# Histogram of a four-layer graph network: one-hot rows of seven tiles by one instruction, and more work inside the histogram's block

## The chip, the cores and the metric

The kernel runs on one core of one Trainium2 chip. The metric is the device time of one execution in microseconds (us), the median over the runs shown. Engines are named as in the profile: PE is TensorE (its weight loads are PEld), DVE is VectorE, ACT is ScalarE, POOL is GpSimd, and SP only issues transfers and waits.

## The reference

Four graph layers run one after another over 100,000 nodes of 64 values and 50,000 edges, each with a residual and a layer norm. The part that matters here is what they all build on: `src` and `dst` are arbitrary node numbers, and each layer sums messages per node.

```python
edge_index = jnp.stack([src, dst])
x = _layernorm(x + _L0_gnn_ref(x, ..., edge_index, edge_type_200), axis=-1)
x = _layernorm(x + _L1_gnn_ref(x, edge_index, ..., 4), axis=-1)
x = _layernorm(x + _L2_gnn_ref(x, edge_index, edge_weight, L2_gnn_W, L2_gnn_bias), axis=-1)
x = _layernorm(x + _L3_gnn_ref(x, edge_index, ...), axis=-1)
...
# inside each layer: messages of edges are added up at their node
jax.ops.segment_sum(msgs, head_ids, num_segments=N_ENTITIES)
```

So the kernel sorts the edges by node in its first stages and needs, for every node, how many edges it has and at which row of the sorted edges they end.

## The kernel before

The program is a row of blocks. A block gives each engine its own list of instructions, and the next block begins when all engines have come to the end of theirs. The first blocks load the edge lists, sort two lists of 50,176 keys on DVE (`order_keys`) and read the sorted keys back (`read_keys`). Then come three blocks that this case is about; after them `round_weights`, `edge_fields` and the layers proper, which take the rest of the 12.5 ms.

**histogram** counts, for `k = 0` (source) and `k = 1` (target), how often each node number occurs. A number is split in a low digit (256 values) and a high digit (392 values). The 50,176 edges lie as 392 tiles of 128. For each tile and each `k`, DVE makes a one-hot row of 256 (L212) and one of 392 (L214) per edge, in fp16, by comparing `t.iota` (0, 1, 2, ... in fp16) with the digit, a scalar per partition in fp32. PE multiplies the two (L255), two matmuls of 128 x 392 per tile and `k`, and sums all tiles in PSUM. Four slots of one-hots lie between DVE and PE, with the semaphores `ready` and `used`. When all tiles are counted, a chain of small steps turns the counts into the tables `ends`, `in_degree` and `last_in`, for both `k` together: copies (L220), prefix sums over PE and DVE (L223 to L234), transposes (L271) and copies (L238), then three stores by SP (L278 to L280).

In the same block POOL issues 300 of 392 indirect gathers (L292, `payload_rows`): each fetches one payload row of 8 values for each of 128 partitions, by indices in the SBUF tensor `t.place`. Nobody in this block waits for them.

**weights** is the next block. SP loads `x_ends`, the first two pieces of x, 41 small weights (L903) and the other 14 pieces of x (L906). POOL issues the other 92 gathers and waits for all 392 (`t.got_s`). ACT widens x by one column, the `ends`, and writes it as the table `xe`: 16 pieces, each two copies (L986, L987) and a store (L989), with two buffers. DVE prepares the weights (L911 to L955). At the very end ACT takes the tanh of the relation scores (L994), PE multiplies it (L975) and DVE copies the result (L960); in ACT's list this stands behind the whole copy of x.

```python
            act.wait_ge(pe_done, 3)
            for m in range(2):
                ins = nc.scalar.activation(th[:, m, :], ps[:, 1 + m, 0:R], ACT.Tanh)
```

**round_weights** (`chain_tail`, L2304) follows. The table `xe` is first read in the block `edge_scores`, the payload rows in `edge_fields`.

The second set of 392 gathers by L292 (`k = 1`) is issued much later, 250 of them under the first hop of the attention (`heads`, L1422 and L1478), the rest after it. The attention's last hop computes its messages by L1437 and L1442, four instructions of each in a row with no wait between them:

```python
for h in range(H):
    ins = nc.vector.scalar_tensor_tensor(head(msg[:, u % 2], h), head(msg[:, u % 2], h), 1.0,
                                         t.att_e[:, h, at].unsqueeze(2).to_broadcast([P, CT, D]), ALU.mult, ALU.mult)
```

Of the kernel before, what the change touches and what calls it, by code (L numbers as in the profile page):

```python
# [173 lines left out]
def histogram(nc, t, lo, hi):  # L174


    with ExitStack() as ctx:  # L177
# [3 lines left out]
        def sem(name):  # L181
            return ctx.enter_context(semaphore(nc, name))

        SLOTS = 4
        oh = sb("onehots", [P, SLOTS, 2, BLK + NBLK], F16)
# [6 lines left out]
        ready = sem("onehots_ready")  # L192
        used = sem("onehots_used")
        zero = sem("hist_zero")
        chain = sem("hist_chain")
        pe = sem("hist_pe")
        stored = sem("hist_stored")
        block = ctx.enter_context(nc.Block())

        @block.gpsimd  # L200
        def _(pool):
            payload_rows(nc, t, t.raw, 0, range(EARLY), t.got_s)

        @block.vector
        def _(dve):
            nc.vector.memset(zeros[:], 0.0).then_inc(zero, 1)
            @repeat(dve, TILES // SLOTS)
            def _(i):
                for u in range(SLOTS):
                    wait(dve, used, i * SLOTS + u + 3 - SLOTS)  # L210
                    for k in range(2):
                        nc.vector.tensor_scalar(oh[:, u, k, 0:BLK], t.iota[:, 0:BLK],  # L212
                                                lo[:, k, bass.ds(i * SLOTS + u, 1)], None, ALU.is_equal)
                        last = nc.vector.tensor_scalar(oh[:, u, k, BLK:], t.iota[:],  # L214
                                                       hi[:, k, bass.ds(i * SLOTS + u, 1)], None, ALU.is_equal)
                    last.then_inc(ready, 1)
            dve.wait_ge(used, TILES + 2)
            c = Chain(dve, chain)
            for k in range(2):
                c.link(nc.vector.tensor_copy(cnt[:, k, :, :], ps[:, 2 * k:2 * k + 2, 0:NBLK]))  # L220
            for k in range(2):
                dve.wait_ge(pe, 2 * k + 1)
# [4 lines left out]
                dve.wait_ge(pe, 2 * k + 2)  # L227
# [7 lines left out]
            for k in range(3):  # L235
                for g in range(4):
                    dve.wait_ge(pe, 4 + 4 * k + g + 1)
                    c.link(nc.vector.tensor_copy(t.turned[:, k, g, :], ps[0:Q, 4 + g, 0:BLK]))  # L238

        @block.tensor  # L240
        def _(pe_):
            pe_.wait_ge(zero, 1)
            for k in range(2):
                for m in range(2):

                    ins = nc.tensor.matmul(ps[:, 2 * k + m, 0:NBLK], zeros[:, 0:P], zeros[:],
                                           start=True, stop=False, skip_group_check=True)
                ins.then_inc(used, 1)
            @repeat(pe_, TILES // SLOTS)
            def _(i):  # L250
                for u in range(SLOTS):
                    pe_.wait_ge(ready, i * SLOTS + u + 1)
                    for k in range(2):
                        for m in range(2):
                            ins = nc.tensor.matmul(ps[:, 2 * k + m, 0:NBLK], oh[:, u, k, m * P:(m + 1) * P],  # L255
                                                   oh[:, u, k, BLK:], start=False, stop=False, skip_group_check=True)
                    ins.then_inc(used, 1)
            for k in range(2):
                pe_.wait_ge(chain, [2, 4][k])
                for m in range(2):  # L260
                    ins = nc.tensor.matmul(ps[:, 5, 0:NBLK], t.ones[:], cnt[:, k, m, :], start=m == 0, stop=m == 1)
                ins.then_inc(pe, 1)
                pe_.wait_ge(chain, [2, 14][k])
                nc.tensor.matmul(ps[:, 6, 0:NBLK], t.beforef[:], cnt[:, k, 0, :], start=True, stop=True)
                nc.tensor.matmul(ps[:, 7, 0:NBLK], t.ones[:], cnt[:, k, 0, :], start=True, stop=False)
                nc.tensor.matmul(ps[:, 7, 0:NBLK], t.beforef[:], cnt[:, k, 1, :], start=False, stop=True).then_inc(pe, 1)
            for k, source in enumerate((node[:, 0], cnt[:, 1], node[:, 1])):
                for g in range(4):
                    pe_.wait_ge(chain, 26 if k == 0 else 26 + 4 * (k - 1) + g + 1)
                    for m in range(2):  # L270
                        ins = nc.tensor.transpose(ps[0:Q, 4 + g, m * P:(m + 1) * P],  # L271
                                                  source[:, m, g * Q:(g + 1) * Q], t.ident[:])
                    ins.then_inc(pe, 1)

        @block.sync
        def _(sp):
            sp.wait_ge(chain, 38)
            sp.dma_start(t.ends.rearrange("(g q a) o -> q g (a o)", g=4, q=Q), t.turned[:, 0, :, :]).then_inc(stored, 16)  # L278
# [5 lines left out]
EARLY = 300  # L284
# [234 lines left out]
def sort_edges(nc, ctx, t, w):  # L519

    with ExitStack() as ctx2:
# [13 lines left out]
        histogram(nc, t, lo, hi)  # L535
# [281 lines left out]
def weights(nc, ctx, t, w):  # L817
# [24 lines left out]
    with ExitStack() as c2:  # L842
# [15 lines left out]
        XC = 16  # L858
        narrow, wide = tmp("x_narrow", [P, 2, J // XC, D]), tmp("x_wide", [P, 2, J // XC, D + 1])
        ends = tmp("x_ends", [P, J])  # L860
        x_in, x_out = ([sem(f"{n}{u}") for u in range(2)] for n in ("x_in", "x_out"))
        x_wide, ends_in = sem("x_wide"), sem("x_ends_in")

        def part(table, m):
            return table.rearrange("(p j) w -> p j w", p=P)[:, m * (J // XC):(m + 1) * (J // XC), :]

# [24 lines left out]
        @block.gpsimd  # L891
        def _(pool):
            payload_rows(nc, t, t.raw, 0, range(EARLY, TILES), t.got_s)
            pool.wait_ge(t.got_s, 16 * TILES)

        @block.sync
        def _(sp):
            sp.dma_start(ends[:], t.ends.rearrange("(p j) o -> p (j o)", p=P)).then_inc(ends_in, 16)
            for m in range(2):
                sp.dma_start(narrow[:, m % 2], part(w["x"], m)).then_inc(x_in[m % 2], 16)  # L900
# [3 lines left out]
            for m in range(2, XC):  # L904
                sp.wait_ge(x_wide, m - 1)
                sp.dma_start(narrow[:, m % 2], part(w["x"], m)).then_inc(x_in[m % 2], 16)  # L906
# [73 lines left out]
        def _(act):  # L980
            act.wait_ge(ends_in, 16)
            for m in range(XC):
                act.wait_ge(x_in[m % 2], 16 * (m // 2 + 1))
                if m >= 2:
                    act.wait_ge(x_out[m % 2], 16 * (m // 2))
                nc.scalar.copy(wide[:, m % 2, :, D], ends[:, m * (J // XC):(m + 1) * (J // XC)])  # L986
                nc.scalar.copy(wide[:, m % 2, :, 0:D], narrow[:, m % 2]).then_inc(x_wide, 1)  # L987
                act.wait_ge(x_wide, m + 1)
                act.dma_start(part(t.xe, m), wide[:, m % 2]).then_inc(x_out[m % 2], 16)  # L989
            for u in range(2):  # L990
                act.wait_ge(x_out[u], 16 * XC // 2)
# [2074 lines left out]
```

## Time and profile before

| | us |
|---|---|
| median of 3 runs (lowest, highest) | 12554.07 (12519.73, 12554.91) |
| the profiled execution, its own time | 12529.88 |
| span of the profiled execution, first to last instruction | 12527.8 |
| histogram block, from DVE's first instruction to the next block's first | 262.4 to 709.3 |
| weights block, to the next block's first instruction | 709.3 to 868.9 |
| TensorE clock, mean of the span | 0.637 of full |

The profile is one execution. Its times count from the span's start. 2.1 us of its own time lie outside the span. The engines' busy shares over the whole span say little here, because the change touches only the stretch from 262 to 869 us; what ends a block is read from the rows of that stretch.

### The profile page before, as it was taken

What the parts mean: (1) busy time and instruction counts of PE and PEld (TensorE: products, weight loads), DVE (VectorE), ACT (ScalarE), POOL (GpSimd) and SP (SyncE); (2) the same over time, 40 slices, a digit from 0 to 9 for tenths busy, and PEclk for the clock granted to TensorE, in tenths of its full rate; (3) what the DMA queues carried; (4) which work ended last, traced back from release to release, by engine and by line L of the source; (5) the groups of instructions that cost most, each with busy time, mean ns of one, the idle gap of its engine ahead of it and who ended that gap; (6) DMA issues with size and microseconds to landing.
All of it is one profiled execution on the core that took longest, in us unless ns stands there. A gap on an engine that the chain in (4) does not pass through costs nothing. (4 is left out here: it accounts for less than half of the span.)

```text
span 12527.8 us, 106638 instructions
## 1 busy us (share of the span) xinstructions
PE 5198.5 (41%) x22423; PEld 3551.4 (28%) x22423; DVE 6192.8 (49%) x12511; ACT 2524.4 (20%) x5103; POOL 7971.7 (64%) x7868
## 2 busy tenths in 40 slices
PE   2908994000000344455566778433301223622255
PEld 1302221000000344454445556322101222522234
DVE  8921115677878544475455779533233222521126
ACT  0012221022222222222232333111000000300044
POOL 1747774776767777727676755577677776077710
PEclk9959997555555555567677777655555555755576
DMA  4042222444545211286555656322132222711167
GB/s 176 3 176 57 58 58 75 155 149 150 166 148 168 65 40 42 88 276 162 153 170 164 203 172 194 98 57 59 49 78 59 36 35 56 212 27 23 23 240 258
DMA packets 1006915, 1433.80 MB, mean 114 GB/s; under 512 B 591793, under 2 KB 692965, under 8 KB 996426
## 3 DMA queue, kind: packets, MB, share of 16 engines
q1 hardware_dynamic: 703032, 1057.66, 26.3%
q0 software_dynamic: 277408, 257.07, 10.1%
q10 hardware_dynamic: 26354, 117.78, 2.3%
q8 instruction: 35, 0.57, 0.0%
q14 instruction: 86, 0.70, 0.0%
HBM read 851.10 MB, written 715.31 MB: 125 GB/s over the span
## 5 line engine op out<-in xcount | busy, mean ns | idle before, releaser
L2508 POOL DMA_INDIRECT r_got<-state,r_gather_idx x1176 | 1187.1, 1009 | 493.1 <-issue 353.2
L292 POOL DMA_INDIRECT payload_or_bias_rows<-payload,place x784 | 905.8, 1155 | 663.1 <-ACTq L177 259.9
L1343 POOL DMA_INDIRECT hop_got<-edges_b,hop_gather_idx x784 | 789.0, 1006 | 272.3 <-issue 238.5
L1343 POOL DMA_INDIRECT hop_got<-edges_a,hop_gather_idx x784 | 782.1, 998 | 266.4 <-issue 255.6
L1594 PE MATMUL hop_ps_into<-hop_out,span_s 128*128 128x256 f32 (+1 forms) x10 | 5.6, 661 | 2044.9 <-DVE hop_out L1478 2044.1
L1346 POOL DMA_INDIRECT gin_got<-x,gin_gather_idx x392 | 373.9, 954 | 502.8 <-ACT gin_runs_now L1520 383.7
L1478 DVE SCALAR_TENSOR_TENSOR hop_out<-hop_out,hop_runs_now,hop_ps_msg 128x256 f32<-128x256 f32 x1176 | 565.6, 481 | 52.6 <-DVE hop_ps_msg L1431 2.9
L1594 PEld LDWEIGHTS hop_ps_into<-hop_out,span_s 128*128 128x128 f32 x10 | 2.5, 312 | 2047.4 <-DVE hop_out L1478 2046.3
L1354 POOL DMA_INDIRECT sum<-hop_out,hop_put_idx x392 | 431.3, 1100 | 119.5 <-issue 119.5
L2517 POOL DMA_INDIRECT x<-r_yt,r_put_idx x392 | 403.8, 1030 | 144.1 <-issue 112.7
L2646 DVE TENSOR_REDUCE r_stat<-r_sq 128x14 f32<-128x896 f32 x196 | 212.0, 1082 | 550.8 <-ACT r_sq L2825 550.4
L1049 POOL DMA_INDIRECT sc_got<-xe,sc_idx x392 | 395.4, 1009 | 130.3 <-issue 126.3
L2733 PE MATMUL r_ps_t<-ident,r_gx 128*128 128x128 f32 x588 | 127.9, 384 | 832.7 <-DVE r_gx L2624 832.7
L1354 POOL DMA_INDIRECT sum_s<-cheb_out,cheb_put_idx x392 | 396.5, 1012 | 119.4 <-issue 119.4
L1126 DVE SCALAR_TENSOR_TENSOR sc_leaky<-sc_raw 4x896 f32<-4x896 f32 x56 | 60.4, 1079 | 822.8 <-ACT sc_raw L1100 822.8
L1049 POOL DMA_INDIRECT sc_got<-in_x,sc_idx x392 | 387.8, 989 | 120.2 <-issue 117.9
L1354 POOL DMA_INDIRECT sum_s<-gin_out,gin_put_idx x392 | 388.1, 990 | 119.4 <-issue 119.4
L1429 DVE TENSOR_TENSOR hop_ps_msg<-hop_ps_side,hop_got 128x1792 f32<-128x1792 f32 x168 | 341.5, 2033 | 245.7 <-DMA hop_got<-edges_a,hop_gather_idx 163.4
L1531 ACT COPY hop_got<-hop_zeros 128x1792 f32<-128x1792 f32 x224 | 377.4, 1685 | 418.9 <-DVE hop_ps_msg L1429 314.3
L2594 DVE SCALAR_TENSOR_TENSOR r_acc<-r_acc,r_runs_now,r_got 128x64 f32<-128x64 f32 x1173 | 334.8, 285 | 255.2 <-DMA r_got<-state,r_gather_idx 216.0
L1346 POOL DMA_INDIRECT cheb_got<-cheb_rows,cheb_gather_idx x392 | 374.5, 955 | 132.3 <-issue 132.3
L1346 POOL DMA_INDIRECT cheb_got<-x,cheb_gather_idx x392 | 376.3, 960 | 123.3 <-issue 119.2
(709 smaller groups left out, 16869.3 us busy)
## 6 DMA issues: line engine op xcount, KB each, us to landing
edges_a<-hop_out SPq DMA_DIRECT2D x112, 896.0 KB
edges_b<-hop_out SPq DMA_DIRECT2D x112, 896.0 KB, 4.3
hop_side<-x_dst SPq DMA_DIRECT2D x280, 224.0 KB, 4.4
r_in<-state SPq DMA_DIRECT2D x112, 448.0 KB, 4.7
r_own<-state SPq DMA_DIRECT2D x84, 448.0 KB, 5.4
g_rows<-r_gx SPq DMA_DIRECT2D x84, 448.0 KB, 2.9
own<-first_y SPq DMA_DIRECT2D x56, 462.0 KB
xt<-first_second SPq DMA_DIRECT2D x56, 462.0 KB, 4.7
```

The costliest lines, as they stand in the source:

```text
L292: nc.gpsimd.indirect_dma_start(out=rows[:, n, :], out_offset=None, in_=t.pay, in_offset=bass.IndirectOffsetOnAxis(t.place[:, k, n:n + 1], ...
L1049: pool.indirect_dma_start(out=got[:, u, c, cols], out_offset=None, in_=rows, in_offset=bass.IndirectOffsetOnAxis(idx[:, u, g, c:c + 1], 0) ...
L1343: pool.indirect_dma_start(out=got[:, u, c, :], out_offset=None, in_=table, in_offset=at, bounds_check=EP - 1, oob_is_err=False).then_inc(g ...
L1346: pool.indirect_dma_start(out=got[:, u, c, :], out_offset=None, in_=table, in_offset=at).then_inc(gathered[u], 16)
L1354: pool.indirect_dma_start(out=target, out_offset=bass.IndirectOffsetOnAxis(pidx[:, u, c:c + 1], 0), in_=out[:, u % 2, c, :], in_offset=Non ...
L1429: nc.vector.tensor_tensor(m, four(scaled), g, ALU.add).then_inc(added, 1)
L1478: nc.vector.scalar_tensor_tensor(acc[:, u % 2, c, 0:M], before, runs_now[:, u % 2, c:c + 1], terms[:, c, :], ALU.mult, ALU.add).then_inc(l ...
L1531: nc.scalar.copy(got[:, u], zeros[:]).then_inc(zeroed[u], 1)
L2508: pool.indirect_dma_start(out=got[:, n, c, :], out_offset=None, in_=table, in_offset=bass.IndirectOffsetOnAxis(gidx[:, n, c:c + 1], 0)).th ...
L2517: pool.indirect_dma_start(out=t_out, out_offset=bass.IndirectOffsetOnAxis(pidx[:, s, c:c + 1], 0), in_=yt[:, s, c, :], in_offset=None, bou ...
L2594: nc.vector.scalar_tensor_tensor(acc[:, s, at, :], before, runs_now[:, s, at:at + 1], got[:, n, c, 0:CW], ALU.mult, ALU.add).then_inc(link ...
L2646: nc.vector.tensor_reduce(stat[:, k, 0, :], sq[:, k], AX.X, ALU.add).then_inc(summed[k], 1)
```

## The change

The one-hots are made for seven tiles by one instruction. `tensor_scalar` (one tensor and a scalar per partition) becomes `scalar_tensor_tensor` with two tensors: the iota, repeated 7 times, and the digits of 7 tiles, each repeated over its row. The two `k` are done one after the other, so all that follows from `k = 0` (the `ends`) is done before `k = 1` is counted. The copy of x into `xe` moves from the weights block into the histogram's block, on ACT and SP, where it waits for the `ends`. All 392 gathers and the wait for them are in the histogram's block.

```diff
-            payload_rows(nc, t, t.raw, 0, range(EARLY), t.got_s)
+            payload_rows(nc, t, t.raw, 0, range(TILES), t.got_s)
+            pool.wait_ge(t.got_s, 16 * TILES)
...
-            @repeat(dve, TILES // SLOTS)
-            def _(i):
-                for u in range(SLOTS):
-                    wait(dve, used, i * SLOTS + u + 3 - SLOTS)
-                    for k in range(2):
-                        nc.vector.tensor_scalar(oh[:, u, k, 0:BLK], t.iota[:, 0:BLK],
-                                                lo[:, k, bass.ds(i * SLOTS + u, 1)], None, ALU.is_equal)
-                        last = nc.vector.tensor_scalar(oh[:, u, k, BLK:], t.iota[:],
-                                                       hi[:, k, bass.ds(i * SLOTS + u, 1)], None, ALU.is_equal)
-                    last.then_inc(ready, 1)
-            dve.wait_ge(used, TILES + 2)
             c = Chain(dve, chain)
             for k in range(2):
+                @repeat(dve, TURN)
+                def _(i):
+                    for u in range(2):
+                        at = bass.ds((i * 2 + u) * B, B)
+                        wait(dve, used[k][u], i)
+                        for digit, low, high in ((lo, 0, BLK), (hi, BLK, BLK + NBLK)):
+                            wide_as = [P, B, high - low]
+                            ins = nc.vector.scalar_tensor_tensor(oh[:, u, :, low:high], t.iota[:, 0:high - low].unsqueeze(1).to_broadcast(wide_as),
+                                                                 0.0, digit[:, k, at].unsqueeze(2).to_broadcast(wide_as), ALU.add, ALU.is_equal)
+                        ins.then_inc(ready[k][u], 1)
+                for u in range(2):
+                    dve.wait_ge(used[k][u], TURN)
                 c.link(nc.vector.tensor_copy(cnt[:, k, :, :], ps[:, 2 * k:2 * k + 2, 0:NBLK]))
...
         @block.tensor
...
+                        pe_.wait_ge(ready[k][u], i + 1)
+                        for n in range(B):
+                            for m in range(2):
+                                ins = nc.tensor.matmul(ps[:, 2 * k + m, 0:NBLK], oh[:, u, n, m * P:(m + 1) * P],
+                                                       oh[:, u, n, BLK:], start=False, stop=False, skip_group_check=True)
+                        ins.then_inc(used[k][u], 1)
...
+        @block.scalar
+        def _(act):
+            act.wait_ge(ends_in, 16)
+            for m in range(XC):
...
+                act.dma_start(part(t.xe, m), wide[:, m % 2]).then_inc(x_out[m % 2], 16)
...
         @block.sync
         def _(sp):
+            for m in range(2):
+                sp.dma_start(narrow[:, m % 2], part(x, m)).then_inc(x_in[m % 2], 16)
+            sp.wait_ge(chain, 17)
```

DVE in the histogram, from its first instruction, before (`onehots` are the slots, a branch with line 59 begins or closes a loop, `ISA` and `REGISTER_ALU` compute addresses):

```order
L206 MEMSET hist_zeros 128x196
L212 TENSOR_SCALAR onehots<-iota,digit_lo 128x256
L214 TENSOR_SCALAR onehots<-iota,digit_hi 128x392
...
L59 COMPARE_AND_BRANCH
L220 COPY counts<-hist_ps 128x784 x2
L223 SCALAR_TENSOR_TENSOR inclusive<-ones,hist_ps 128x392
L225 TENSOR_TENSOR base_hi<-inclusive,hist_ps 128x392
```

DVE in the same place now, with the steps of `k = 0` and the beginning of `k = 1`:

```order
L213 MEMSET hist_zeros 128x196
L223 SCALAR_TENSOR_TENSOR onehots<-iota,digit_lo 128x7x256
L223 SCALAR_TENSOR_TENSOR onehots<-iota,digit_hi 128x7x392
...
L59 COMPARE_AND_BRANCH
L228 COPY counts<-hist_ps 128x784
L231 SCALAR_TENSOR_TENSOR inclusive<-ones,hist_ps 128x392
...
L246 COPY turned<-hist_ps 98x256 x4
L223 SCALAR_TENSOR_TENSOR onehots<-iota,digit_lo 128x7x256
```

There were 1568 one-hot instructions and are now 224, each of 1792 or 2744 elements a partition, and the 17 steps that lead to the `ends` stand between the two halves.

POOL from the histogram's block on, before (each row a branch into or out of a block, or its work):

```order
L200 UNCONDITIONAL_BRANCH
L292 DMA payload_or_bias_rows<-payload,place 128x8 x300
L177 UNCONDITIONAL_BRANCH
L891 UNCONDITIONAL_BRANCH
L292 DMA payload_or_bias_rows<-payload,place 128x8 x92
L842 UNCONDITIONAL_BRANCH
```

And now:

```order
L206 UNCONDITIONAL_BRANCH
L320 DMA payload_or_bias_rows<-payload,place 128x8 x392
L180 UNCONDITIONAL_BRANCH
L727 UNCONDITIONAL_BRANCH
```

The 92 gathers of the weights block have moved ahead of the histogram's end, and POOL has no instruction in the weights block any more.

## Rows read from the trace of the kernel before

**Rows 1.** Busy time by stretch: stretch, length, engines (count), PEclk, DMA share, GB/s
```profile
262.00:635.00 373.00, 342.90 (x1616) 131.62 (x1616) 359.93 (x1607) 0.00 (x0) 291.55 (x246) 0.98 0.07 6
635.00:703.00 68.00, 0.00 (x0) 0.00 (x0) 0.00 (x0) 0.00 (x0) 51.54 (x55) 0.50 0.08 5
703.00:868.50 165.50, 3.74 (x14) 2.75 (x14) 14.04 (x63) 47.62 (x34) 86.87 (x92) 0.50 0.85 322
```
**Rows 2.** Instructions in order of time, end of the histogram and beginning of weights
```profile
602.97 1.98 DVE L220 COPY counts<-hist_ps 128x784 f32<-128x784 f32 x2 [0.93 <-PE hist_ps L255]
629.62 0.33 SPq L278 DMA_DIRECT2D ends<-turned  x1
702.06 0.94 POOL L292 DMA_INDIRECT payload_or_bias_rows<-payload,place  x1 [0.30 <-issue]
709.34 0.35 SPq L898 DMA_DIRECT2D x_ends<-ends  x1
```
**Rows 3.** Instructions in order of time, weights block to the next one
```profile
744.57 0.18 PEld L966 LDWEIGHTS w_ps<-ident,rel 100*64 100x64 f32 x2 [116.29 <-DMA att<-in_L_gnn_att_r]
758.93 1.70 PE L970 MATMUL w_ps<-relt,w_r 64*128 64x200 f32 x4 [13.81 <-DVE relt L957]
866.14 0.56 ACT L994 ACTIVATE rel_tanh<-w_ps 128x200 f32<-128x200 f32 x2 [5.28 <-DMA xe<-x_wide]
868.87 0.11 DVE L2304 MEMSET chain_tail<- 128x65 f32 x1 [0.35 <-PEq L842]
```
**Rows 4.** Line L987, ACT's wide copy of x: duration ns min/median/max, first and last start
```profile
L987 ACT COPY x_wide<-x_narrow x16: 2799/2801/2807, 716.9 to 858.0; 128x3136 f32<-128x3136 f32 x16
```
**Rows 5.** Lines L212 and L214, the one-hots of before, same columns
```profile
L212 DVE TENSOR_SCALAR onehots<-iota,digit_lo x784: 165/277/308, 262.6 to 601.5; 128x256 f16<-128x256 f16 x196
L214 DVE TENSOR_SCALAR onehots<-iota,digit_hi x784: 305/313/379, 262.6 to 601.7; 128x392 f16<-128x392 f16 x196
```
**Rows 6.** DVE instructions with two tensors: count, busy us, mean ns, idle before
```profile
L1422 DVE TENSOR_TENSOR hop_msg<-hop_side,att_edges 128x1792 f32<-128x1792 f32 x56 | 113.1, 2020 | 4.0 <-DMA hop_side<-x_dst 2.3 <-issue 0.4
L1442 DVE SCALAR_TENSOR_TENSOR hop_msg<-hop_msg,att_edges 128x448 f32<-128x448 f32 x224 | 125.0, 620 | 7.1 <-DVE hop_msg L1437 0.2
L2664 DVE SCALAR_TENSOR_TENSOR r_v<-r_v,beta_c 128x896 f32<-128x896 f32 x84 | 92.0, 1096 | 2.9
L223 DVE TENSOR_TENSOR_SCAN inclusive<-ones,hist_ps 128x392 f32<-128x392 f32 x2 | 1.9, 972 | 1.8 <-PE hist_ps L261 1.8
```
**Rows 7.** PE's first matmuls of the histogram, in order of time
```profile
263.98 0.15 PEld L255 LDWEIGHTS hist_ps<-onehots 128*128 128x128 f16 x1 [0.17 <-issue]
...
266.26 4.00 PEld L255 LDWEIGHTS hist_ps<-onehots 128*128 128x128 f16 x24 [0.17 <-DVE onehots L214]
```
**Rows 8.** POOL's gathers by line, stretches 262.5:602.5, 635:703 and 2105:2425, in this order
```profile
L292 POOL DMA_INDIRECT payload_or_bias_rows<-payload,place x223 | 269.2, 1207 | 330.4 <-ACTq L177 259.9 <-issue 70.5
L292 POOL DMA_INDIRECT payload_or_bias_rows<-payload,place x55 | 51.9, 943 | 16.8 <-issue 16.8
L292 POOL DMA_INDIRECT payload_or_bias_rows<-payload,place x181 | 262.4, 1450 | 58.1 <-issue 58.1
```
**Rows 9.** DVE and POOL in order of time, two places
```profile
2299.05 2.02 DVE L1422 TENSOR_TENSOR hop_msg<-hop_side,att_edges 128x1792 f32<-128x1792 f32 x1
2299.22 2.67 POOL L292 DMA_INDIRECT payload_or_bias_rows<-payload,place  x1 [0.31 <-issue]
...
8373.67 1.09 DVE L2667 SCALAR_TENSOR_TENSOR r_r<-r_v,r_x 128x896 f32<-128x896 f32 x1
8373.72 1.85 POOL L2508 DMA_INDIRECT r_got<-state,r_gather_idx  x1 [0.30 <-issue]
```
**Rows 10.** The same, under four instructions without a wait between them
```profile
4407.03 2.23 DVE L1437 SCALAR_TENSOR_TENSOR hop_msg<-hop_side,hop_got 128x448 f32<-128x448 f32 x4 [8.66 <-DMA hop_got<-edges_b,hop_gather_idx]
4407.08 1.46 POOL L1354 DMA_INDIRECT sum<-hop_out,hop_put_idx  x1 [0.30 <-issue]
```
**Rows 11.** Line L1354, all scatters of that block, ns min/median/max, first and last start
```profile
L1354 POOL DMA_INDIRECT sum<-hop_out,hop_put_idx x392: 977/1022/1461, 4194.4 to 5221.7; - x196
```

## What the trace of before says of the change

> **What bounds the kernel now.** I read first the busy time by stretch, for who works where. From 262 to 635 us DVE and PE are busy nearly throughout; from 635 to 703 only POOL works; from 703 to 868.5 the DMA engines are 85% busy and the compute engines are not [rows 1]. Then the instructions in order of time, for what ends each block. DVE makes its last one-hots just before 602, the steps on the counts run from 602.97 to SP's first store at 629.62, and then the block only waits for POOL: its 300th gather begins at 702.06, ends at 703.0, and the next block's first instruction comes at 709.34, 6.3 us later [rows 2]. So the histogram's block is bound by POOL, for its last 70 us by nothing else.
>
> In the weights block the loads are in at 744.57, 35.2 us after the block's begin; PE has made the relation products at 760.6 (758.93 + 1.70). The tanh that follows stands in ACT's list behind the copy of x and begins at 866.14, and the next block begins 2.7 us later, at 868.87 [rows 3]. The copy takes from 716.9 to 866.1, of which ACT computes 16 x 2.8 = 45 us [rows 4]; the rest is transfer, hence the 85%. That block is bound by the copy of x. Its other work would take 35.2 + 16.0 + 2.7 = 54 us.
>
> **One-hots, the new instruction.** Before, 784 pairs took from 262.6 to 602.0, so 0.433 us a pair, and a pair's two instructions take 277 and 313 ns for 256 and 392 elements [rows 5]. Seven tiles of one k cost 3.03 us. The new instruction reads two tensors, and the rows of this kind run at one element a step: 1792 elements in 2020 ns, 448 in 620 and 896 in 1096 [rows 6]. Between the first two lie 1344 elements and 1400 ns, so 1.042 ns an element and 0.15 us fixed. Not held by a wait, four of 448 take 2.23 us, a spacing of (2.23 - 0.62)/3 = 0.537 us, which is 448 x 1.042 and 0.07 on top [rows 10]. So the new ones come every 1792 x 1.042 + 70 = 1.94 us and 2744 x 1.042 + 70 = 2.93 us: 4.87 us for seven tiles, and for 56 groups of each k, 112 x 4.87 = 545 us against 340.
>
> No row has fp16 elements in such an instruction. Its cost is bounded below by the old pairs (3.03 us a group, 340 in all) and above by the slowest row of two streams, the scan of L223, whose 392 elements take 972 ns or 2.1 ns each [rows 6] (9.6 us a group, 1075 in all). I take the rate of L1442, which has the same form, a second operand repeated over the innermost elements; here too that operand, the digits, is fp32. The Trainium skill, in "Vector Engine (DVE) Microarchitecture Reference", Points that are easy to get wrong, has a rule against this change: a scalar_tensor_tensor with two SBUF sources that are not bf16 has half the throughput. By the rule the one-hots would take some 1075 us, by the rows 545. L1442 and L2664 are of this kind, fp32 from SBUF, and run at 1.04 ns an element, so the trace disagrees.
>
> PE has 14 matmuls a group. Their spacing is 0.15 + 0.17 = 0.32 us at the lower level of the clock, with which the block begins, and 4.00/24 = 0.167 after it has risen [rows 7]: 2.3 or 4.5 us. Both lie under DVE's 4.87, with two buffers. At the lower level the cover is 0.4 us a group less the handshake; each 0.1 us beyond it would add 11 us.
>
> **The rest of the histogram's chain.** It takes 26.7 us for both k together, 602.97 to 629.62 [rows 2]. Split in two, the second k's first steps no longer lie under the first's; I add 4. PE's last group after DVE's last instruction is now 14 matmuls, 2.3 to 4.5 us, twice, with the waits 9. Together 40 us. DVE's end: 262.6 + 545 + 40 = 848.
>
> **The gathers.** With DVE idle a gather takes 943 ns and comes every 1.25 us; beside the old one-hots 1207 ns, and under the attention's first hop 1450 [rows 8]. Why, the order of time shows. A gather began at 2299.22 under an instruction with two SBUF tensors (L1422, from 2299.05 to 2301.07) and took 2.67 us, to 2301.89: 0.82 after that instruction's end. The same at 8373.72: L2667 ends at 8374.76, the gather at 8375.57 [rows 9]. A free gather ends 0.94 after its beginning, so it needs something at 0.12 us which such a DVE instruction holds until its end. The Trainium skill, in "SBUF — State Buffer", Who interferes with whom, says that a DVE instruction with two SBUF inputs makes a GpSimd instruction that reads SBUF wait; but it also infers that descriptor generation needs only the write side, by which these gathers would run on. The trace agrees with the first and not with the second: both gathers are held [rows 9].
>
> What happens where DVE's instructions follow each other with no wait? In a group of four the gather let in at the first boundary: it began at 4407.08, 0.05 after the first, and took 1.46; the first ended at 4407.65, and 0.12 + 0.45 + 0.86 = 1.43 [rows 10]. Of 392 scatters there none took over 1461 ns [rows 11], so none missed a boundary. Then in the new loop a gather is let in at each end of a DVE instruction; the next one asks 0.82 + 0.30 + 0.12 = 1.24 us later, in the midst of the next instruction (1.94 or 2.93 us), and is held to its end. **One gather per DVE instruction**: 224 in 545 us, 2.43 us each, where 1.48 was the pace before (223 in 340 us with 70.5 idle). Bounds: 1.25 us if nothing holds them, 4.87 if they get in only once a group. I take 2.43, since both facts behind it are in rows. In the chain's 40 us fit 32, less what its own two-tensor steps hold: 29.
>
> At 848 thus 253 gathers are done and 139 are left: 139 x 1.25 = 173.5, to 1021.5. With the 6.3 us of before the weights block begins at 1027.8. The explicit wait for the landings I cost at nothing, as those 6.3 us held the block's end with the last landing already.
>
> **The copy of x.** The ends are ready at 262.6 + 272.5 + 18 = 553, some 5 us later back in SBUF. The copy took 149 us and lies from 558 to 707, under 320 us of one-hots and gathers; it costs nothing, and would even with the gathers free (DVE ends at 848). SP's loads of x stand ahead of its last two stores there, at 707 and thus long before 848. In the weights block its 149 us leave the 54 of the other work: 1027.8 + 54 = 1082. POOL has nothing queued there, and nobody there waits for it.
>
> **Sum.** Round_weights begins at 1082 instead of 868.9: +213 us. Nothing later is changed. Against the profiled execution, 12529.9, this gives 12743. That run lies 24 us under the median of three and 10 over the lowest; I put the median of the changed kernel at 12750. What the two moves give, 105 us off the weights block (159.5 to 54), is less than what the one-hots and their hold on the gathers cost (the block's end from 709 to 1028, 319 us).
>
> **Rivals.**
> Gathers not held: POOL ends at 263 + 490 = 753, DVE at 848 ends the block at 854 and weights at 909: +40, 12570. Against it stand the two held gathers [rows 9]. Chance 0.05. This is what the inference in "SBUF — State Buffer" of the Trainium skill, Who interferes with whom, would give.
> Gathers starve within a group, because its two instructions are queued back to back: 112 + 29 done at 848, 251 x 1.25 = 314, end 1222: +353, 12883. The let-in at the first boundary speaks against it, but those instructions last 0.6 us [rows 10, 11]. Chance 0.06.
> Half the rate on DVE, that of the scan: DVE ends at 1378, again 139 gathers follow, end 1612: +743, 13270. L1442 and L2664 speak against it [rows 6]. Chance 0.04. The rule of the Trainium skill on such sources, in "Vector Engine (DVE) Microarchitecture Reference", leads to the same time.
> The other side: the repeated digit is read once per row of 256 or 392 and the port is then free, so that the instruction acts like one with a single tensor, held off nothing and two elements a step. A group takes 2.5 us, DVE ends near 583, POOL at 753, weights at 813: -55, 12475. It decides only if a gather's pace is under (808.6 - 263)/392 = 1.39 us and a group under (808.6 - 302.6)/112 = 4.52 us. L1422 and L1442 repeat an operand in this way and show neither [rows 6, 9]. Chance 0.04.
>
> **How the numbers follow.** The forecast holds 0.81; its own range is 12700 to 12790 (each 0.1 us a group adds 11, each gather let in more or less 1.25). The range 12680 to 12860 takes in up to 80 missed boundaries towards the starving case. About 0.3% is what a measurement tells from no change. Faster by more: 0.04. Within it: 0.03, over half of the first rival, which lies on that bound. Slower: 0.93.
>
> **What would show it.** One-hot instructions of 2.02 and 3.01 us; gathers in the loop in pairs with ends 0.82 us after each of them, 224 in all; POOL alone from about 848 to 1021 at 1.25 us; the copy of x done by 710; a weights block of 54 us. I am wrong if the one-hots are shorter than 2.0 us, if gathers of 0.94 us lie under them, or if two gathers fit or none fits in an instruction.

## The result, and the profile after

| | us |
|---|---|
| after, median of 8 runs (lowest, highest) | 12739.38 (12725.48, 12747.35) |
| before, median of 8 runs on the same chip | 12554.49 (12519.73, 12562.93) |
| ratio, with its 95% interval | 1.0150 (1.0139, 1.0161) |
| the profiled execution, its own time, and its span | 12738.92, 12737.1 |

The change makes the kernel 1.5% slower. Between the two profiled spans lie 209.3 us. Nearly all of it, 211.2 us, is there when round_weights begins, at 1080.10 instead of 868.87 [rows 3]. Between the medians lie 185 us, because the profiled execution of before was 24 us under its median.

The busy time by stretch, of the kernel after (columns as in [rows 1]): first loop of one-hots, second loop, the stretch behind them, the weights block.

```profile
262.00:538.00 276.00, 186.01 (x788) 85.86 (x788) 272.76 (x114) 0.00 (x0) 239.75 (x113) 0.82 0.07 13
560.00:832.00 272.00, 182.37 (x781) 84.75 (x780) 265.54 (x112) 44.08 (x30) 234.41 (x115) 0.83 0.46 180
850.00:1026.00 176.00, 0.00 (x0) 0.00 (x0) 0.00 (x0) 0.00 (x0) 130.78 (x140) 0.50 0.07 3
1033.00:1080.00 47.00, 3.73 (x14) 2.75 (x14) 12.68 (x62) 0.56 (x2) 0.00 (x0) 0.50 0.08 16
```

In the two stretches DVE is busy for 99% and 98% of the time. The stretches are a little longer or shorter than the loops. Of the loops themselves (263.0 to 535.4 and 550.5 to 823.2) each has 112 one-hot instructions, and 112 gathers end in each. Then POOL works alone for 176 us, where it did so for 68 before. The groups of instructions from 262 to 840 us of the same kernel:

```profile
L320 POOL DMA_INDIRECT payload_or_bias_rows<-payload,place x245 | 496.6, 2027 | 340.5 <-POOLq L512 260.4 <-issue 80.1
L223 DVE SCALAR_TENSOR_TENSOR onehots<-iota,digit_hi 128x2744 f16<-128x2744 f16 x112 | 338.1, 3018 | 0.0
L223 DVE SCALAR_TENSOR_TENSOR onehots<-iota,digit_lo 128x1792 f16<-128x1792 f16 x112 | 226.8, 2025 | 0.2
```

The one-hots take what L1442's rate says [rows 6]. The mean gather takes 2027 ns, where it took 1207 [rows 8]. The timeline of DVE and POOL shows why; column one is the start, column two the duration:

```profile
272.70 2.02 DVE L223 SCALAR_TENSOR_TENSOR onehots<-iota,digit_lo 128x1792 f16<-128x1792 f16 x1
273.90 1.63 POOL L320 DMA_INDIRECT payload_or_bias_rows<-payload,place  x1 [0.30 <-issue]
274.63 3.01 DVE L223 SCALAR_TENSOR_TENSOR onehots<-iota,digit_hi 128x2744 f16<-128x2744 f16 x1
275.84 2.62 POOL L320 DMA_INDIRECT payload_or_bias_rows<-payload,place  x1 [0.30 <-issue]
277.56 2.02 DVE L223 SCALAR_TENSOR_TENSOR onehots<-iota,digit_lo 128x1792 f16<-128x1792 f16 x1
...
821.35 2.62 POOL L320 DMA_INDIRECT payload_or_bias_rows<-payload,place  x1 [0.31 <-issue]
824.28 0.95 POOL L320 DMA_INDIRECT payload_or_bias_rows<-payload,place  x1 [0.30 <-issue]
...
841.76 0.35 SPq L308 DMA_DIRECT2D in_degree<-turned  x1
...
1025.62 0.94 POOL L320 DMA_INDIRECT payload_or_bias_rows<-payload,place  x1 [0.30 <-issue]
1032.77 0.59 DVE L919 MEMSET dense<- 128x128 f32 x4 [191.04 <-PEq L180]
...
1077.37 0.56 ACT L991 ACTIVATE rel_tanh<-w_ps 128x200 f32<-128x200 f32 x2 [403.63 <-PE w_ps L978]
...
1080.10 0.11 DVE L2301 MEMSET chain_tail<- 128x65 f32 x1 [0.35 <-PEq L870]
```

The gather of 273.90 asks while the instruction of 272.70 runs; that ends at 274.72 and the gather at 275.53, 0.81 later. The next ends at 278.46, 0.82 after 277.64. Of the 223 gathers of this kernel that asked while a one-hot instruction ran, 222 ended 0.81 to 0.83 us after it. The exception is the very first, with 1.00. A group of seven tiles takes 4.86 us (272.70 to 277.56) and lets two gathers in. As soon as the one-hots are over, gathers take 0.95 us. SP's store at 841.76 marks the end of the histogram's other work; 246 gathers are done by then, and 146 follow.

### The profile page after: what moved, and what is told of

The parts are those of the page before. It is cut to its first block and busy times, and to the rows that moved or that the text cites. A ratio compares the mean times of both kernels' runs of the same rounds, so it can differ in the third digit from the quotient of the medians.

```text
span 12737.1 us, 103406 instructions
## 1 busy us (share of the span) xinstructions
PE 5264.1 (41%) x22423; PEld 3606.6 (28%) x22423; DVE 6397.5 (50%) x11167; ACT 2522.6 (20%) x5103; POOL 8182.6 (64%) x7868
## 5 line engine op out<-in xcount | busy, mean ns | idle before, releaser
L320 POOL DMA_INDIRECT payload_or_bias_rows<-payload,place x784 | 1106.6, 1411 | 662.6 <-POOLq L512 260.4
L1351 POOL DMA_INDIRECT sum_s<-cheb_out,cheb_put_idx x392 | 397.6, 1014 | 119.4 <-issue 119.4
```

The costliest lines, as they stand in the source:

```text
L320: nc.gpsimd.indirect_dma_start(out=rows[:, n, :], out_offset=None, in_=t.pay, in_offset=bass.IndirectOffsetOnAxis(t.place[:, k, n:n + 1], ...
L1351: pool.indirect_dma_start(out=target, out_offset=bass.IndirectOffsetOnAxis(pidx[:, u, c:c + 1], 0), in_=out[:, u % 2, c, :], in_offset=Non ...
```

## The experiments

All times are medians in us; "r_w" is where round_weights begins in the profiled execution (868.9 before, 1080.1 after). Each quoted passage is what was expected of a run before it was made. "Shut-out" below means a gather that stays out over many ends of DVE instructions.

| run | time | ratio to before (95%) | r_w |
|---|---|---|---|
| e4 | 12749.31 | 1.0159 (1.0143 to 1.0175) | 1074.8 |
| e1 | 12708.62 | 1.0125 (1.0109 to 1.0141) | 1038.5 |
| e2 | 12544.42 | 0.9992 (0.9983 to 1.0001) | 871.8 |
| e3 | 12573.42 | 1.0018 (1.0008 to 1.0028) | 895.8 |
| e6 | 12754.53 | 1.0178 (1.0162 to 1.0194) | 1095.3 |
| e8 | 12480.89 | 0.9960 (0.9947 to 0.9974) | 842.3 |
| e9 | 12473.19 | 0.9957 (0.9944 to 0.9971) | 801.8 |
| e10, one run | 12771.8 | | 1096.4 |
| e11, one run | 12704.59 | | 1012.1 |
| e12, one run | 12673.61 | | 1023.2 |
| e13 | 12611.20 | 1.0065 (1.0048 to 1.0082) | 947.3 |
| e14 | 12482.85 | 0.9962 (0.9948 to 0.9976) | 829.4 |

**The parts of the change, one by one.** e4 is the kernel before with the new instruction alone (both k of a tile group in one loop, copy of x and 92 gathers left in the weights block). e1 is the kernel after with `payload_rows(..., range(EARLY), ...)` in the histogram and the rest in the weights block, EARLY = 300. e2 is the kernel after with the old one-hots:

```diff
-                        for digit, low, high in ((lo, 0, BLK), (hi, BLK, BLK + NBLK)):
-                            ...
-                            ins = nc.vector.scalar_tensor_tensor(...)
+                        for n in range(B):
+                            one = bass.ds((i * 2 + u) * B + n, 1)
+                            nc.vector.tensor_scalar(oh[:, u, n, 0:BLK], t.iota[:, 0:BLK], lo[:, k, one], None, ALU.is_equal)
+                            ins = nc.vector.tensor_scalar(oh[:, u, n, BLK:], t.iota[:], hi[:, k, one], None, ALU.is_equal)
```

> The kernel before with the new one-hot instruction for seven tiles alone: both k still counted side by side, 300 gathers in the histogram and 92 in weights, the copy of x in weights. Theory: DVE ends at 838, the 300th gather at 905, the weights block begins at 912 and takes its 159.5 us: round_weights at 1071, 203 us slower than before, about 12757. Rival (the two parts cost each other, the gathers are slow because the copy of x runs beside them): far less, at most DVE's own 205 us minus the 70 us in which only GpSimd worked, +135, about 12690.

> The changed kernel with 92 of the 392 gathers put back into the weights block. Theory (GpSimd's 392 gathers bound the stretch, one let in per DVE instruction while one-hots are made, 1.25 us each afterwards): at DVE's end, 842 us, 244 are done, 56 more end at 912, the weights block begins at 918 and is bound by its 92 gathers (115 us), round_weights begins at 1040 instead of 1080: 40 us faster than the changed kernel, about 12699. Rival (the block is bound by something else that grew with the copy of x, such as transfers): no change, 12739.

> The changed kernel with the old one-hot instructions (tensor_scalar, one tile each), all else as changed. Theory: DVE ends at 637 with 251 gathers done at their old pace of 1.5 us, 141 more end at 813, round_weights begins at 867, against 869 in the kernel before: 213 us faster than the changed kernel and within 0.1% of the kernel before, about 12550. So the moves alone are worth nothing, since the gathers only change their block. Rival (the moves alone win the 112 us by which the weights block got shorter, and the new instruction costs 320): about 12440, 0.9% faster than before.

All three came out near the theory, within 5 us of its r_w. The new instruction alone (e4) costs 206 us of r_w and the whole slowdown. The two moves alone (e2) gain nothing: the 92 gathers and the copy of x leave the weights block, but the histogram grows by as much, since POOL sets its end. With the new instruction in place, putting the 92 gathers back gains 42 us (e1), as they then lie beside the weights' loads.

**Is it the second SBUF tensor?** e3 is the kernel after with the iota read from PSUM, where DVE copies it ahead of each loop. The digits stay in SBUF.

```diff
+                nc.vector.tensor_copy(ps[:, 4, 0:NBLK], t.iota[:]).then_inc(begun, 1)
+                dve.wait_ge(begun, k + 1)
...
-  nc.vector.scalar_tensor_tensor(oh[...], t.iota[:, 0:high - low].unsqueeze(1).to_broadcast(wide_as),
+  nc.vector.scalar_tensor_tensor(oh[...], ps[:, 4, 0:high - low].unsqueeze(1).to_broadcast(wide_as),
```

> The changed kernel with the iota read from PSUM (copied there before each k) in the new instruction, so that it has one SBUF tensor and one PSUM tensor instead of two SBUF tensors. Theory (a DVE instruction with two SBUF tensors holds the gathers): gathers of 0.94 us every 1.25 us under the one-hots, the last at 757; DVE, which takes some 0.06 us more an instruction, ends at 850 and sets the block's end; round_weights at about 902: 178 us faster than the changed kernel, about 12560. Rival (gathers are slowed by any long DVE instruction, or by PE's and ACT's work): gathers at 2.4 us as now, no change, 12739.

It is. The groups of instructions of e3 from 262 to 900 us:

```profile
L322 POOL DMA_INDIRECT payload_or_bias_rows<-payload,place x392 | 370.1, 944 | 390.6 <-POOLq L514 259.5 <-issue 131.1
L225 DVE SCALAR_TENSOR_TENSOR onehots<-hist_ps,digit_hi 128x2744 f16<-128x2744 f32 x112 | 336.2, 3002 | 0.0
L225 DVE SCALAR_TENSOR_TENSOR onehots<-hist_ps,digit_lo 128x1792 f16<-128x1792 f32 x112 | 225.2, 2011 | 0.3
```

DVE is as long at work as in the kernel after, 3002 and 2011 ns, and the 392 gathers take 944 ns in the mean, as with DVE idle. The time falls from 12739 to 12573. The copy in PSUM is also fp32 instead of fp16, but that is not what frees the gathers: L1422 and L2667 read two fp32 tensors from SBUF and held theirs [rows 9]. So of the 211 us of r_w, 184 go with the hold on the gathers. The other 27 are a balance: DVE now sets the end of the histogram, and weights begins 139 us later than in the kernel before (848.5 instead of 709.4), but its block takes 47 us instead of 159.

**More boundaries for the gathers?** e6 is the kernel after with the hi one-hot in two instructions, of four and of three tiles:

```diff
-  for digit, low, high in ((lo, 0, BLK), (hi, BLK, BLK + NBLK)):
+  for digit, low, high, c0, c1 in ((lo, 0, BLK, 0, B), (hi, BLK, BLK + NBLK, 0, 4), (hi, BLK, BLK + NBLK, 4, B)):
...
```

> The changed kernel with the one-hots of the high digit made by two instructions, of 4 and of 3 tiles, instead of one of 7. The elements are the same, DVE gets 112 instructions more. Theory (a gather is let in only at the end of a DVE instruction with two SBUF tensors, whatever its length): three gathers in a group of seven tiles instead of two, 336 under the one-hots. DVE is slowed by 8 us and ends at 850 with about 357 gathers done; the other 35 end at 893, round_weights begins at 947 instead of 1080: 133 us faster than the changed kernel, about 12606. Rival (gathers lose a share of DVE's busy time, whatever the instructions' length): no gain, 8 us slower, 12747.

This one missed by 149 us, and its time is near what the rival says (12747). But the rival's mechanism isn't there. The timeline of POOL and DVE of e6 shows three gathers a group as in the theory, up to the 226th, then something else (the DVE rows join the two hi instructions):

```profile
626.69 3.09 DVE L224 SCALAR_TENSOR_TENSOR onehots<-iota,digit_hi 128x1568 f16<-128x1568 f16 x2
627.91 1.40 POOL L321 DMA_INDIRECT payload_or_bias_rows<-payload,place  x1 [0.30 <-issue]
629.61 0.99 POOL L321 DMA_INDIRECT payload_or_bias_rows<-payload,place  x1 [0.30 <-issue]
630.90 1.63 POOL L321 DMA_INDIRECT payload_or_bias_rows<-payload,place  x1 [0.30 <-issue]
632.84 1.40 POOL L321 DMA_INDIRECT payload_or_bias_rows<-payload,place  x1 [0.30 <-issue]
643.62 189.16 POOL L321 DMA_INDIRECT payload_or_bias_rows<-payload,place  x1 [9.38 <-issue]
...
828.82 3.14 DVE L224 SCALAR_TENSOR_TENSOR onehots<-iota,digit_hi 128x1568 f16<-128x1568 f16 x2
...
833.08 0.95 POOL L321 DMA_INDIRECT payload_or_bias_rows<-payload,place  x1 [0.30 <-issue]
```

One gather stays out for 189.16 us, over more than a hundred ends of DVE instructions, and is let in when the one-hots are over: the last ends at 831.96, the gather at 832.78, again 0.82 later. Ahead of it POOL is idle for 9.38 us. Every kernel here has an idle time of 3.1 to 3.3 us ahead of its 114th gather, and one ahead of the 227th, so 113 later. One ahead of the 340th is there where more than 340 gathers stand in one block, and not where a block ends at the 300th (0.3 us). Here it is the 227th, the idle time is longer, and the copy of x (561.6 to some 692 us) runs beside it. In the kernel after, the 227th comes at 809.60, when the copy is done. The shut-out outlasts the copy, as the busy time of e6 from 692 us on shows, with no DMA traffic at all (the last two figures) and the gather still out:

```profile
692.00:832.00 140.00, 93.75 (x398) 43.45 (x396) 139.96 (x86) 0.00 (x0) 140.00 (x1) 0.82 0.00 0
```

e10 is the same kernel once more. e11 is e4 with the hi one-hot in two, without the copy beside. e12 and e13 are e6 with the copy of x held back, until the second loop is over (e12), or until 23 of its 56 groups are counted (e13):

```diff
             sp.wait_ge(stored, 16)
+            sp.wait_ge(chain, 18)          # e12
+            sp.wait_ge(used[1][0], 12)     # e13, in place of the line above
             sp.dma_start(ends[:], t.ends.rearrange("(p j) o -> p (j o)", p=P)).then_inc(ends_in, 16)
```

> The same kernel as the one with the hi one-hot in two parts, once more. There one gather, the 227th, took 189 us, and round_weights began at 1095. If that belongs to the kernel (a place where it always comes to), the gather that follows the long idle time of POOL is again the 227th, it ends 0.82 us behind the last one-hot at about 833, and round_weights begins at 1095 (12755 us). If it was an accident of one execution, three gathers a group go on, and round_weights begins near 950 (about 12606 us). The ratio of 1.018 over three rounds speaks for the first.

> The kernel before with the new instruction alone (12749 us), and here with its hi one-hot made in 4 and 3 tiles: no copy of x beside the one-hots, all 300 early gathers chained. Theory A, the copy of x is what turns held gathers into a shut-out: three gathers a group of 4.93 us throughout, all 300 issued near 760, the weights stage begins at about 854, where the histogram ends, and round_weights 160 us later, at 1014 (about 12690 us). Theory B, three boundaries a group bring it about, whatever runs beside: the gather behind one of POOL's long idle times (each 113th gather) stays out until the one-hots end at about 815, the rest of the 300 take until 907 at 1.25 us each, weights begin at 914 and round_weights at 1075 (about 12750 us).

> The kernel with the hi one-hot in two parts, with the copy of x held back until the second loop of one-hots is over (its load of ends waits for the counts of k = 1). Theory A, the copy of x turns held gathers into a shut-out: three gathers a group up to about 815, some 340 issued by then, the rest done by 885; the copy of x, 126 us long, now runs from 840 to 969 and ends the histogram; weights begin near 975 and round_weights near 1024 (about 12683 us). Theory B, the copy has no part in it: a gather of over 150 us again, the gathers end at 1040, round_weights begins at 1095 (about 12755 us).

> The kernel with the hi one-hot in two parts, and the copy of x now begins behind the 23rd of the 56 groups of the second loop, at about 680 (its load of ends waits for that), so that it runs from 680 to about 806: still wholly beside the one-hots, but behind the 227th gather (about 640) and ahead of the 340th (about 826), the two before which POOL has its long idle time. Theory A1, the shut-out comes where that idle time of POOL (3.2 us, 9.4 and 11.7 under the copy) meets the copy: three gathers a group throughout, 340 issued by 826, all by 895, weights near 901, round_weights near 949, 12607 us. Theory A2, the copy's traffic beside the one-hots is enough at any gather: a gather of tens of us or more between 680 and 806, in the worst case out until 832, then 392 less some 250 at 1.25 us: gathers done near 1010, round_weights near 1065, 12720 us.

The 227th gather, from each kernel's timeline of POOL. e10:

```profile
645.73 186.90 POOL L321 DMA_INDIRECT payload_or_bias_rows<-payload,place  x1 [11.65 <-issue]
```

e11:

```profile
641.19 1.75 POOL L292 DMA_INDIRECT payload_or_bias_rows<-payload,place  x1 [3.18 <-issue]
```

e12:

```profile
637.02 1.72 POOL L322 DMA_INDIRECT payload_or_bias_rows<-payload,place  x1 [3.21 <-issue]
```

e13:

```profile
637.30 1.66 POOL L322 DMA_INDIRECT payload_or_bias_rows<-payload,place  x1 [3.26 <-issue]
```

The shut-out belongs to the kernel (e10), is gone without the copy of x beside the one-hots (e11, e12), and in this kernel needs the copy at the 227th gather: in e13 the copy runs from 673 to some 812, all beside the one-hots, no gather is lost, and three a group go on. Which part of the copy matters (ACT's work, SP's loads or the transfers) was not tried. The forecasts for r_w were 1014, 1024 and 949, the measured starts 1012.1, 1023.2 and 947.3. With the shut-out gone the split does what e6 was meant to do: 12611 instead of 12739, still more than before.

**Toward a faster kernel.** e8 has the old one-hots in the new structure and 352 of the gathers in the histogram (EARLY = 352). e9 has in addition e3's form of the new instruction for k = 1 only. e14 is e8 with the copy of x held back to the 41st group of the second loop, by `sp.wait_ge(used[1][0], 21)` at the place shown above.

> The changed kernel with the old one-hot instructions and the last 40 of the 392 gathers in the weights block, beside its own 47 us of work. Theory (GpSimd's gathers bound the stretch): the 352nd gather at about 767, the weights block from 774, its 40 gathers and their landing until about 826, round_weights at 830 against 869 in the kernel before: 39 us faster than before, a ratio of 0.997. Rival (the blocks are bound by their own work and the gathers' place is indifferent): as e2_old_onehots, ratio 0.999 to 1.000.

> As e8_old_onehots_split, but for k = 1 the new instruction with the iota in PSUM, which does not hold the gathers. Theory: DVE ends at 263 + 170 + 15 + 272 + 20 = 740, GpSimd's 352nd gather ends at 733 (1.5 us each in the first 170 us, 1.25 after), the weights block begins near 748 and ends with its own work and its 40 gathers at about 800: 69 us faster than before, ratio 0.9945. Rival (the gathers' pace does not come back with PSUM when the copy of x runs beside them): ratio 0.997 or more.

> The old one-hots in the new structure with 352 gathers in the histogram (12481 us; there too the 227th gather, at 585, followed 16 us of idle time and took 40 us, until the one-hots were over), and here with the copy of x held back until the 41st of the 56 groups of the second loop, at about 580, where the 227th gather is past (about 572). If the shut-out comes where POOL's long idle time meets the copy, whatever the one-hots are made by, both are gone: the 352 gathers are done near 735 instead of 782, the weights block begins near 741 and takes its 55 us, round_weights begins near 797 instead of 842: 12435 us, a ratio of 0.9925. If the copy shuts out gathers wherever it lies beside one-hots, some 40 us of them are lost between 580 and 622 again and the time stays at 12480.

All three beat both kernels, e9 by 0.43% (0.29 to 0.56). Their intervals overlap, so no order among the three is shown. e9 came out as forecast in r_w (801.8 against 800); its 352nd gather ended at 740.3 instead of 733, since an idle time of 18 us ahead of the 227th was not in the forecast. e8 missed by 12 us of r_w, and e14 by 32, and their 227th gathers say something more. e8, the timeline of POOL and DVE:

```profile
568.06 1.02 POOL L320 DMA_INDIRECT payload_or_bias_rows<-payload,place  x1 [0.30 <-issue]
585.22 39.88 POOL L320 DMA_INDIRECT payload_or_bias_rows<-payload,place  x1 [16.14 <-issue]
...
623.66 0.39 DVE L222 TENSOR_SCALAR onehots<-iota,digit_lo 128x256 f16<-128x256 f16 x1
623.86 0.42 DVE L223 TENSOR_SCALAR onehots<-iota,digit_hi 128x392 f16<-128x392 f16 x1
625.40 0.95 POOL L320 DMA_INDIRECT payload_or_bias_rows<-payload,place  x1 [0.30 <-issue]
```

e14, the timeline of POOL:

```profile
596.72 1.41 POOL L321 DMA_INDIRECT payload_or_bias_rows<-payload,place  x1 [0.30 <-issue]
598.43 1.41 POOL L321 DMA_INDIRECT payload_or_bias_rows<-payload,place  x1 [0.30 <-issue]
608.02 1.21 POOL L321 DMA_INDIRECT payload_or_bias_rows<-payload,place  x1 [8.19 <-issue]
```

e9, the timeline of POOL, one-hots from PSUM:

```profile
580.11 0.94 POOL L329 DMA_INDIRECT payload_or_bias_rows<-payload,place  x1 [18.05 <-issue]
```

In e8 the shut-out is there under the old instruction too, with a single SBUF tensor: 39.88 us, to 0.82 after the last one-hot at 624.28. While it lasts, those instructions take 0.36 and 0.39 us in the median instead of 0.28 and 0.31, though a pair still comes every 0.427 us. So it isn't a property of the new instruction.

In e14 the forecast failed at its first step. It had put the 227th gather at 572 by the pace of e8. It came at 608 and met the copy after all. This time the idle time was 8.19 us and the gather took 1.21. The busy time from 454 to 570 us of e14, e8 and e2, in this order (columns as in [rows 1], POOL is the fifth):

```profile
454.00:570.00 116.00, 96.29 (x532) 49.51 (x532) 114.58 (x535) 0.00 (x0) 94.98 (x70) 0.98 0.06 3
454.00:570.00 116.00, 93.93 (x518) 48.32 (x518) 114.46 (x521) 41.21 (x28) 88.86 (x87) 0.98 0.95 372
454.00:570.00 116.00, 96.49 (x534) 49.72 (x535) 114.62 (x537) 41.21 (x28) 94.97 (x70) 0.98 0.95 376
```

In e14 gathers took 1.41 us, one every 1.71 us, the time of four pairs of one-hots; in e8 1.02 us, one every 1.32, the time of three. The copy does not decide which: e2 has it beside the gathers as e8 does, and has the pace of e14. The kernel before has both paces with no copy, 1.02 us up to its 114th gather and 1.41 after it. e2 also shows what this does to the meeting: its copy ends at 583, its 227th gather comes at 603, and takes 1.14 us. What chooses the pace is open.

So, shown: in all three shut-outs the gather after POOL's long idle time met the copy of x, and in every kernel here whose 227th gather came clear of the copy there was none. Also shown: the meeting makes that idle time longer, 8 to 18 us instead of 3.2, and doesn't always shut the gather out (e9, with the one-hots from PSUM; e14, with old ones). What separates e8 from e14 is open, and so is what POOL does in its idle time; neither was tried.

## Why the prediction was right

**One-hots.** Forecast 4.87 us a group, measured 4.86. With an fp16 iota and fp32 digits it takes 2025 ns for 1792 elements, 1.04 per element with the fixed part off, as L1442 [rows 6]. The rule of the Trainium skill in "Vector Engine (DVE) Microarchitecture Reference", Points that are easy to get wrong, that two SBUF sources which are not bf16 halve the throughput, does not hold in the sense in which the prediction read it, half of one element a step: with one of the two sources in PSUM (e3) the same elements take 2011 ns. Whether bf16 sources would be faster no run here tests.

**One gather per DVE instruction.** Forecast by the two held gathers [rows 9]; measured 112 beside 112 instructions in each loop, with ends 0.82 us after theirs. That the cause is the second SBUF tensor is shown by e3. The old pace that the prediction sets beside it, 1.48 us, does not follow from its rows: (269.2 + 70.5)/223 is 1.52 [rows 8]; nothing in the sum uses it. The prediction also goes too far with the Trainium skill, "SBUF — State Buffer", Who interferes with whom. A gather here reads its indices from SBUF (`t.place`), and for an instruction that reads SBUF the rule of the Trainium skill there is that it contends with a DVE instruction with two SBUF inputs, which the trace bears out. The inference of the Trainium skill that descriptor generation needs the write interface is neither confirmed nor refuted, since no run has a gather without that read.

**The count at DVE's end.** Forecast 253 gathers at 848, measured 246 at 841.8. The chain's term was mis-sized, 34 instead of 40 us; in those 6 us lie 5 gathers. POOL's idle times of 3.2 us, which the forecast had left out, account for the rest: two before 841.8, and one behind it, ahead of the 340th. From 146 instead of 139 left, the last gather ended at 1026.56 instead of 1021.5. Behind it 6.2 us, forecast 6.3.

**The weights block.** Forecast 54 us, measured 47.3. The term of 35.2 us for the loads was mis-sized: the relation products start 29.7 us after the block begins. It was taken from a block in which SP issued the small weights beside the traffic of x. First and last of them, before and after:

```profile
710.90 0.60 SPq L903 DMA_DIRECT2D w_ht<-in_L_gnn_W_h  x1
741.62 1.23 SPq L903 DMA_DIRECT2D att<-in_L_gnn_att_r  x2
...
1034.23 0.60 SPq L914 DMA_DIRECT2D w_ht<-in_L_gnn_W_h  x1
1059.46 1.24 SPq L914 DMA_DIRECT2D att<-in_L_gnn_att_r  x2
```

SP begins with them 1.5 us after the block's beginning in both kernels, and issues all (45 by the trace, not 41 as in the section on the kernel before) in 26.5 us instead of 32.0. The DMA engines were 70% busy then and are 13% now; that this is the cause was not tried. The two errors, +5 us on the last gather and -7 on this block, nearly cancel by chance: r_w 1080.1 against 1082.

**The copy of x.** Forecast 149 us, hidden under the one-hots. From its first instruction to the issue of its last store it took 144 us before (716.7 to 860.9) and takes 117 now (556.56 to 673.76), and it is hidden. But that "it costs nothing" rested on where the 227th gather fell, 136 us behind it, which the forecast had not looked at: where the two meet, as in e6 and e8, it can cost 39 to 189 us of POOL. The reasoning that "none missed a boundary" came from scatters with nothing heavy beside them. Gathers that miss boundaries, as in the rival of starving gathers, do occur, though not in this kernel, not once a group, and under old one-hots too. e6's forecast failed by just that step.

## What to carry to other kernels

A DVE instruction with two SBUF tensors is to be priced with the gathers that POOL issues beside it: count DVE's instructions, since each lets in one gather (shown here for instructions of 1.4 to 3.0 us), and move one operand to PSUM if gathers bound the block. Work that is moved under another engine is free only until it meets what that engine depends on; look for the longest single POOL instruction after such a move, not for the mean. A block whose end is set by POOL gains nothing from work taken off its successor if that work is POOL's too (e2).

## What the runs showed of the hardware

- A gather ends 0.81 to 0.83 us after the end of the DVE instruction with two SBUF tensors under which it asks (222 of 223 held gathers in the kernel after; 0.82 in the rows shown). One that reads one operand from PSUM doesn't hold it (e3: 392 gathers, 944 ns in the mean, the longest 1.14 us).
- POOL is idle for 3.1 to 3.3 us after 113 and after 226 gathers of 128 rows. When x is copied beside it the idle time is 8 to 18 us (e6, e8, e9, e10, e14, with the DMA engines 83% busy or more). The longest one apart from these is 6.7 us, ahead of e3's 340th gather, as its copy ended.
- A gather can stay shut out for as long as DVE's instructions follow each other without a gap: 189.16, 186.90 and 39.88 us, always until 0.82 or 0.83 us behind the last, also when the DMA engines have long been idle (0.00 busy from 692 to 832 us in e6).
- Beside the old one-hots, with the same instructions on DVE, gathers took 1.02 us (one in 1.32) or 1.41 us (one in 1.71), and stayed at one of them for tens of gathers, with the copy of x beside them (e8, e2) and without (both in the kernel before).
